# Building the attention mask per batch, by a product on GpSimd and a conversion on VectorE

### What does this kernel compute?

```python
def _look_around(x, pad_value):                       # previous window and own window, 64 keys each
    padded = jnp.pad(x, pad_width, constant_values=pad_value)
    return jnp.concatenate([padded[:, :-1], padded[:, 1:]], axis=2)

def _local_attention(q, k, v, mask):                  # mask: B x 512 keys
    bq = (q * scale).reshape(b * h, nw, W, d)         # W = 64, nw = 8, 16 heads of 16
    bk, bv = _look_around(k...), _look_around(v...)
    causal = bq_t[..., :, None] >= bq_k[..., None, :]
    valid = (bq_k != -1)[..., None, :]
    kmask = _look_around(mask.reshape(b, nw, W), False)
    full_mask = causal & valid & kmask
    sim = jnp.where(full_mask, jnp.einsum('bnid,bnjd->bnij', bq, bk), jnp.finfo(sim.dtype).min)
    return jnp.einsum('bnij,bnjd->bnid', jax.nn.softmax(sim, axis=-1), bv)

x = x + tanh(g_xattn[0]) * xattn(_layernorm(x), ctx_1024, ctx_1024, mask, W_q, ..., b_o)
x = x + tanh(g_ffn[0]) * moe(_layernorm(x), gate_w, w1, w2)   # top-1 of 16 experts, capacity 160, gelu, F = 1024
```

### What does the change do?

The keys of a batch are now turned into 1 or 0 on GpSimd, with a pad of 64 zeros ahead of them, and multiplied by a constant causal pattern of ones and zeros (two products of 128 x 512, one for even and one for odd windows) into one of two tiles `mask_next`. VectorE converts the product into 0 or 1e30 in a single tile `mask_now` (128 x 1024 elements, `mask_set_of`). The conversion for batch 0 stands where the keys were converted before; the others stand in batches 0, 1 and 2, ahead of the first `low_of` of the next batch, and VectorE waits for its own result. On GpSimd the masks of batches 0 and 1 stay where they were; those of batches 2 and 3 are built behind `norm` 11 of batches 0 and 1.

```diff
--- before.py
+++ after.py
@@ -80,6 +80,7 @@
         idle_rows = sb("idle_rows", [P, 512], BF16)
         head_mask = sb("head_mask", [P, HG])
         parity_mask = sb("parity_mask", [P, 2])
+        causal = sb("causal", [P, 2 * WINDOW], BF16)
         before = sb("before", [P, P], BF16)
         ones = sb("ones", [P, P], BF16)
         ones_f = sb("ones_f", [P, 1])
@@ -101,8 +102,9 @@
         bias_o = sb("bias_o", [P, D])
         bias_og = sb("bias_og", [P, D])
         mask_u8 = sb("mask_u8", [P, B, S], mask.dtype)
-        key_masked = sb("key_masked", [P, B, S], BF16)
-        masks = [sb(f"masks{i}", [P, 2, NW // 2, 2 * WINDOW], BF16) for i in range(B)]
+        key_valid = sb("key_valid", [P, WINDOW + S], BF16)
+        mask_next = [sb(f"mask_next{i}", [P, 2, NW // 2, 2 * WINDOW], BF16) for i in range(2)]
+        mask_now = sb("mask_now", [P, 2, NW // 2, 2 * WINDOW], BF16)
 
         w_raw = sb("w_raw", [P, 4, KD, D])
         gate_raw = sb("gate_raw", [E, D])
@@ -201,7 +203,7 @@
         idle_ready = sem("idle_ready")
         const_step, consts_ready, empty_ready = sem("const_step"), sem("consts_ready"), sem("empty_ready")
         parity_ready, scale_ready = sem("parity_ready"), sem("scale_ready")
-        keys_masked, mask_step, mask_ready = sem("keys_masked"), sem("mask_step"), sem("mask_ready")
+        mask_step, mask_ready, mask_set = sem("mask_step"), sem("mask_ready"), sem("mask_set")
         tanh_ready, bias_ready = sem("tanh_ready"), sem("bias_ready")
         pads_ready = sem("pads_ready")
         wT_ready, wT_taken = sem("wT_ready"), [sem(f"wT_taken_{w}") for w in "qkvog"]
@@ -459,6 +461,7 @@
         def _(pool):
             pool.memset(idle_rows[:], 0.0).then_inc(idle_ready, 1)
             pool.memset(ident[:], 0.0)
+            pool.memset(causal[:], 1.0)
             pool.memset(before[:], 1.0)
             pool.memset(minus_half[:], -0.5)
             pool.memset(eps[:], EPS)
@@ -474,8 +477,12 @@
                                pattern=[[HD, HG]], channel_multiplier=-1).then_inc(const_step, 1)
             pool.affine_select(out=before[:], in_=before[:], compare_op=ALU.is_ge, fill=0.0, base=-1,
                                pattern=[[1, P]], channel_multiplier=-1)
-            for filled in masks:
-                pool.memset(filled[:, 0, 0, 0:WINDOW], MASKED).then_inc(mask_step, 1)
+            for h in range(2):
+                q = slice(h * WINDOW, (h + 1) * WINDOW)
+                pool.affine_select(out=causal[q, WINDOW:], in_=causal[q, WINDOW:], compare_op=ALU.is_ge, fill=0.0,
+                                   base=0, pattern=[[-1, WINDOW]], channel_multiplier=1).then_inc(const_step, 1)
+                pool.wait_ge(const_step, 4 + h)
+            pool.memset(key_valid[:, 0:WINDOW], 0.0)
             pool.memset(kT[:, :, 0:WINDOW], 0.0).then_inc(pads_ready, 1)
             pool.memset(v_shift[0:WINDOW, 0:1, :], 0.0).then_inc(pads_ready, 1)
             pool.memset(empty_row[:, 0:ROW - 1], 0.0).then_inc(empty_ready, 1)
@@ -517,19 +524,20 @@
                                        ).then_inc(shift_ready, 1)
 
             def mask_of(n):
-                flat = masks[n][:].rearrange("p e w k -> p e (w k)")
-                pool.wait_ge(keys_masked, min(n, 1) + 1)
-                pool.tensor_copy(flat[:, 0, WINDOW:], key_masked[:, n, 0:S - WINDOW]).then_inc(mask_step, 1)
-                pool.tensor_copy(flat[:, 1], key_masked[:, n]).then_inc(mask_step, 1)
-                pool.wait_ge(mask_step, B + 2 * n + 2)
-                for h in range(2):
-                    q = slice(h * WINDOW, (h + 1) * WINDOW)
-                    for e in range(2):
-                        pool.affine_select(out=masks[n][q, e, :, WINDOW:], in_=masks[n][q, e, :, WINDOW:],
-                                           compare_op=ALU.is_ge, fill=MASKED, base=0,
-                                           pattern=[[0, NW // 2], [-1, WINDOW]], channel_multiplier=1
-                                           ).then_inc(mask_ready, 1)
-                    pool.wait_ge(mask_ready, value(n, 4, 2 * h + 2))
+                if not 0 <= n < B:
+                    return
+                if n == 0:
+                    pool.wait_ge(mask_in, 16)
+                if n > 1:
+
+                    pool.wait_ge(mask_set, n - 1)
+                pool.tensor_copy(key_valid[:, WINDOW:], mask_u8[:, n]).then_inc(mask_step, 1)
+                pool.wait_ge(mask_step, n + 1)
+                for e in range(2):
+                    keys = key_valid[:, e * WINDOW:e * WINDOW + S].rearrange("p (w k) -> p w k", k=2 * WINDOW)
+                    pool.tensor_tensor(mask_next[n % 2][:, e], keys,
+                                       causal[:].unsqueeze(1).to_broadcast([P, NW // 2, 2 * WINDOW]),
+                                       ALU.mult).then_inc(mask_ready, 1)
 
             def base_of(n):
                 if not 0 <= n < B:
@@ -603,17 +611,14 @@
                 norm(b, 7)
                 norm(b, 8)
                 x1_norm(b - 1, 1)
-                if b == 0:
-                    mask_of(2)
                 norm(b, 9)
                 x1_rstd_of(b - 1, 1)
                 x1_norm(b - 1, 2)
                 norm(b, 10)
                 scatter(b - 2, 3)
                 norm(b, 11)
+                mask_of(b + 2)
                 x1_norm(b - 1, 3)
-                if b == 0:
-                    mask_of(3)
                 norm(b, 12)
                 norm(b, 13)
                 weights(b - 1)
@@ -948,6 +953,15 @@
                 dve.transpose(ctxT[:, :, half * (S // 2):(half + 1) * (S // 2)].rearrange("p k (s r) -> p s k r", r=BLOCK),
                               ctx_blocks[:, blocks].rearrange("p s (r k) -> p s k r", k=KD)).then_inc(ctxT_turned, 1)
 
+            def mask_set_of(n):
+                if not 0 <= n < B:
+                    return
+                dve.wait_ge(mask_ready, value(n, 2, 2))
+                if n > 0:
+                    dve.wait_ge(scores_taken, value(n - 1, UNITS, UNITS))
+                dve.tensor_scalar(mask_now[:], mask_next[n % 2][:], -MASKED, MASKED, ALU.mult, ALU.add).then_inc(mask_set, 1)
+                dve.wait_ge(mask_set, n + 1)
+
             def take_v(n, m, ps):
                 if not 0 <= n < B:
                     return
@@ -964,8 +978,6 @@
                 if not 0 <= n < B:
                     return
                 _, w = window(n, i)
-                if i == 0:
-                    dve.wait_ge(mask_ready, value(n, 4, 4))
                 dve.wait_ge(scores_ready, value(n, CHUNKS, i // 4 + 1))
 
                 if i >= NP_:
@@ -975,7 +987,7 @@
                 dve.sem_inc(dve_waited, 1)
                 for j in range(PAIRS):
                     last = dve.tensor_tensor_reduce(
-                        probs[:, i % NP_, j], ps_scores[j][:, i % 4 * P:(i % 4 + 1) * P], masks[n][:, w % 2, w // 2],
+                        probs[:, i % NP_, j], ps_scores[j][:, i % 4 * P:(i % 4 + 1) * P], mask_now[:, w % 2, w // 2],
                         1.0, 3.0e38, ALU.add, ALU.min, low[:, i % NP_, j:j + 1])
                 last.then_inc(scores_taken, 1)
 
@@ -1182,9 +1194,7 @@
                 dve.tensor_scalar(bias_q[:, e], bias_qk_raw[:, 0], parity_mask[:, e:e + 1], -float(HD) ** -0.5,
                                   ALU.mult, ALU.mult).then_inc(scale_ready, 1)
             dve.wait_ge(consts_ready, 2)
-            dve.wait_ge(mask_in, 16)
-            dve.tensor_scalar(key_masked[:, 0], mask_u8[:, 0], -MASKED, MASKED, ALU.mult, ALU.add).then_inc(keys_masked, 1)
-            dve.tensor_scalar(key_masked[:, 1:B], mask_u8[:, 1:B], -MASKED, MASKED, ALU.mult, ALU.add).then_inc(keys_masked, 1)
+            mask_set_of(0)
             x_stats(1)
             for i in range(4):
                 low_of(0, i)
@@ -1249,6 +1259,7 @@
                 take_probsT(b, 8)
                 weights_of(b - 1)
                 take_att(b, 1)
+                mask_set_of(b + 1)
                 r_total_of(b, 13)
                 low_of(b + 1, 0)
                 low_of(b + 1, 1)
```

### What did one profiled run look like?

The page is one execution under the profiler, slowest core; times in us unless marked ns, Lnnn a source line. Parts: engine busy times, 40 slices in busy tenths (PEclk is TensorE's granted clock), DMA queues, the critical chain, the costliest instruction groups (busy, mean ns, idle before and its releaser), DMA issues.

```text
span 321.3 us, 8432 instructions
## 1 busy us (share of the span) xinstructions
PE 299.7 (93%) x2735; PEld 243.3 (76%) x2736; DVE 193.7 (60%) x950; ACT 174.0 (54%) x660; POOL 164.9 (51%) x217
## 2 busy tenths in 40 slices
PE   7868889999998999998998999999999999999994
PEld 3537656787767767776978789788988989898974
DVE  2688998999889977999873331513325160605133
ACT  3379999998999899989944212111111202111110
POOL 6467869596969777998867112121313121121222
PEclk9998999999999999999999999999999999999999
DMA  7860299316902291124034689698979797897900
GB/s 213 285 95 2 57 331 342 57 24 189 241 35 80 54 311 46 69 88 102 24 130 168 174 230 342 219 361 257 375 206 366 189 363 239 271 347 247 364 32 13
DMA packets 53222, 60.54 MB, mean 188 GB/s; under 512 B 21000, under 2 KB 46112, under 8 KB 51136
## 3 DMA queue, kind: packets, MB, share of 16 engines
q1 hardware_dynamic: 49728, 53.20, 53.4%
q0 software_dynamic: 2560, 6.25, 5.3%
q10 hardware_dynamic: 896, 0.61, 0.6%
HBM read 44.60 MB, written 14.19 MB: 183 GB/s over the span
## 4 chain that ended last, share of the span: by engine, by line
PE 67%; DVE 12%; POOL 7%; issue 6%; DMA 4%; ACT 2%; SPq 1%; POOLq 0%; DVEq 0%
PE bank L1791 19%; PE bank L1816 16%; PE bank L1510 5%; DVE probs L977 4%; PE bank L1841 4%; PE bank L1498 4%; PE bank L1546 3%; PE bank L1532 3%; POOL probs L547 3%; PE bank L1468 3%; PE bank L1454 3%; DMA w<-in_L_ffn_w_dram 2%; PE bank L1570 2%; PE bank L1802 1%; DMA x_all<-in_x_dram 1%
## 5 line engine op out<-in xcount | busy, mean ns | idle before, releaser
L730 ACT ACTIVATE probs<-probs,low 128x128 f32<-128x128 f32 x256 | 99.1, 399 | 2.1 <-DVE low L977 2.1
L547 POOL TENSOR_TENSOR probs<-probs,r_total 128x512 f32<-128x512 f32 x64 | 65.5, 1041 | 18.9 <-DVE r_total L986 18.6
L1791 PEld LDWEIGHTS bank<-xdT,w 128*128 128x128 f32 x480 | 66.5, 190 | 2.2 <-issue 1.6
L1791 PE MATMUL bank<-xdT,w 128*128 128x160 f32 x480 | 68.1, 300 | 0.0
L977 DVE CUSTOM_DVE_ANT_0 probs<-bank,masks 128x128 f32<-128x128 f32 x256 | 57.1, 284 | 5.0 <-issue 2.0
L730 ACT ACTIVATION_READ_ACCUMULATOR probs<-probs,low 128x1 f32 x256 | 50.9, 199 | 0.0
L898 ACT ACTIVATE w_raw<-bank 128x480 f32<-128x480 f32 (+1 forms) x24 | 12.5, 526 | 62.8 <-PE bank L1791 30.0
L663 POOL DMA_INDIRECT out_dram<-base,place x16 | 14.0, 874 | 59.5 <-DVE base L1353 38.0
L672 POOL DMA_INDIRECT out_dram<-base,place x16 | 15.7, 979 | 53.4 <-DVE place L1346 43.7
L898 ACT ACTIVATE x_all<-bank 128x480 f32<-128x480 f32 (+1 forms) x24 | 12.6, 526 | 52.3 <-PE bank L1791 32.2
L1510 PE MATMUL bank<-ident,probs 128*128 128x128 f32 x256 | 37.1, 278 | 3.6 <-ACT probsT L743 1.5
(11 more groups left out here) (155 smaller groups left out, 485.3 us busy)
## 6 DMA issues: line engine op xcount, KB each, us to landing
w<-in_L_ffn_w_dram SPq DMA_DIRECT2D x32, 1024.0 KB
expert_queue<-empty_row SPq DMA_DIRECT2D x1, 5140.0 KB, 18.5
q_blocks<-expert_queue SPq DMA_DIRECT2D x62, 40.0 KB
base<-expert_queue SPq DMA_DIRECT2D x16, 129.0 KB, 4.6
out_dram<-rows SPq DMA_DIRECT2D x4, 512.0 KB, 6.5
x_all<-in_x_dram SPq DMA_DIRECT2D x3, 512.0 KB, 7.1
ctx_blocks<-in_ctx_dram SPq DMA_DIRECT2D x12, 128.0 KB, 7.2
v_shift<-v SPq DMA_DIRECT2D x12, 128.0 KB, 2.4
```

What stands on the lines that cost most here:

```text
L547: pool.tensor_tensor(probs[:, i % NP_], probs[:, i % NP_], r_total[:, i % NP_].unsqueeze(2).to_broadcast([P, PAIRS, 2 * WINDOW]), ALU.mult ...
L730: last = act.activation(probs[:, i % NP_, j], probs[:, i % NP_, j], ACT.Exp, scale=-1.0, bias=low[:, i % NP_, j:j + 1], accum_out=total[:, ...
L1791: last = pe.matmul(ps_hidden[m][:, c * CAP:(c + 1) * CAP], w1_sb[i % 2][:, k, f * P:(f + 1) * P], xdT[i % 2][:, k], start=(k == 0), stop=( ...
```

### How fast was the old version?

| | before |
|---|---|
| time, median of 3 runs | 323.16 us (322.36 to 323.92) |
| profiled execution: its time / span | 323.16 us / 321.3 us |
| TensorE matmul busy | 299.7 us (93%) |
| VectorE busy | 193.7 us (60%) |
| ScalarE busy | 174.0 us (54%) |
| GpSimd busy | 164.9 us (51%) |
| 49 to 165 us: TensorE, VectorE, ScalarE, GpSimd busy | 111.2, 102.9, 109.3, 93.3 of 116 us |
| chain that ended last | PE 67%, DVE 12%, POOL 7%, issue 6%, DMA 4% |

### What happened to the run time?

New time over old: 1.0089, so slower.

| | before | after |
|---|---|---|
| time, median of 10 runs | 323.0 us (321.8 to 323.9) | 325.44 us (324.8 to 328.1) |
| ratio to before, 95% interval | | 1.0089 (1.006 to 1.0118) |
| profiled execution: its time / span | 323.16 / 321.3 us | 324.94 / 323.1 us |
| TensorE, VectorE, ScalarE, GpSimd busy | 299.7, 193.7, 174.0, 164.9 us | 299.4, 199.9, 174.3, 165.7 us |

What follows compares the result with a forecast made beforehand. It took VectorE to bound the kernel mostly up to about 49 us, then mostly TensorE. Start 0, GpSimd's moved mask about 0 and conversions summed to 0 to 0.5 us slower: 323.4 us, from 322.2 to 325.2 us.

Steps and rivals of the forecast that it cites:

- At the start nothing is gained or lost: Start of the kernel: two VectorE key instructions go, GpSimd's products end by 13 to 14 us, before the statistics; 0 us.
- A conversion takes at most 0.63 us, with its wait 0.8 us: VectorE, three later conversions: at most 0.63 us each plus about 0.15 us wait, 2.4 us at most together.
- Each conversion about fits into the idle time ahead of the next projection: VectorE, behind the next batch's first scores: idle 0.84 or 0.79 us takes each conversion; sum 0 to 0.5 us slower.
- GpSimd's extra mask in batch 1 is absorbed by its 3.21 us of idle time: GpSimd, batch 1: the moved mask pushes two normalisations by 2.7 us to 90.5 us, before the scatter; about 0.
- The way to the other side: Later batches: in-order engines don't recover 0.8 us per conversion, ScalarE passes it on; 2.4 us, 325.6 us; slower by over 0.5%: 0.18.

### Why was the prediction wrong?

The prediction said 323.4 us (322.2 to 325.2) and no change; the kernel took 325.44 us, 0.9% slower. **The main cause is VectorE's conversion for the last batch: it waits for GpSimd and takes 2.29 us at a place where VectorE had 0.84 us to spare. With that one conversion left out (the scores of batch 3 then use the mask of batch 2) the kernel takes 323.57 us, ratio 1.0015 (0.9989 to 1.0042) to the kernel before. The stretch of the chain that holds it, from TensorE's second output projection of batch 1 to the logits of batch 2, falls from 52.2 to 50.5 us, the length that it had before.** The second cause, about 0.8 us, is the mask that GpSimd now builds in batch 1: it pushes two of GpSimd's normalisations onto short instructions of VectorE. It lengthens the stretch of batch 1 (between the second output projections of batches 0 and 1), 36.75 us before, to 37.75 us.

- *At the start nothing is gained or lost: right.* The conversion ran at 12.71 us, ahead of the 14.20 us at which x had landed. The first scores were taken at 17.77 us, 17.81 us before. VectorE's small instructions beside GpSimd's products took 1.4 us longer than before, and the wait for x absorbed it.
- *A conversion takes at most 0.63 us, with its wait 0.8 us: this step failed.* As a bound on the instruction alone it holds: 0.43 us with GpSimd idle. But it was scaled from an instruction that no work of GpSimd held up, and carried over to places where GpSimd was at work. There the same instruction took 0.88, 1.08 and 2.29 us. A form that also reduces took 1.21 us wherever it stood, with GpSimd at work or not; put in for the last conversion alone, it cut the stretch by 1.06 us. So of the 2.29 us the larger part was a wait and not work. The kernel before had a sign of it, seen from the other side: the 0.95 us instruction on the keys began at 11.66 us, GpSimd's copy 0.16 us later, and that copy took 1.22 us, where the same one took 0.57 us later on:

```profile
11.82 1.22 POOL L522 COPY masks<-key_masked 128x448 bf16<-128x448 bf16 x1 [3.42 <-DVE key_masked L1186]
...
18.03 0.57 POOL L522 COPY masks<-key_masked 128x448 bf16<-128x448 bf16 x1
```

- *Each conversion about fits into the idle time ahead of the next projection: right twice, wrong the third time.* In batch 0 the 0.88 us cost nothing (13.85 us between the two projections before and after). In batch 1, where 0.84 us were idle, 1.08 us cost at most 0.2 us: with all three conversions left out the stretch was still 0.79 us longer than before, against 1.00 us. In batch 2, 2.29 us less 0.84 us of slack leaves 1.45 us of the 1.67 us that the stretch grew by. The rest is on VectorE beside it: the reciprocal behind the conversion and the first score instruction began 0.15 us later than the conversion's own length gives, and the eight score instructions took 1.83 us (125.50 to 127.33 us) in place of 1.67 us.
- *GpSimd's extra mask in batch 1 is absorbed by its 3.21 us of idle time: right for GpSimd and TensorE, and still wrong in the sum.* The normalisations ended at 90.18 us (90.5 us forecast; 90.9 us without the lead of 0.74 us that this execution had from batch 0), ahead of TensorE's need at 92.39 us. The mask itself took 3.1 us of GpSimd beside a conversion, and not 2.7 us. But that idle time was also when VectorE ran its short slot computation undisturbed. With the normalisations there, a 0.16 us instruction took 1.03 us, and with the conversions gone the one ahead of it (`seen<-seen,seen_add`) took 1.00 us in place of 0.17 us. With the mask put back into batch 0 both were short again and the stretch of batch 1 was 36.70 us, 36.75 us before.
- *The way to the other side, 2.4 us more and 325.6 us, because ScalarE gets the scores late each time: near in size by luck, wrong in cause.* It shared the loss out evenly, 0.8 us to each conversion. The runs give it as about 0, 0.2 and 1.7 us, and 0.8 us to GpSimd's move.

The Trainium skill, page SBUF — State Buffer, section Who interferes with whom, says that VectorE and GpSimd share one pair of ports, that a copy or tensor_scalar in a two-port mode needs the pair and is blocked while GpSimd holds it, but not the form of tensor_scalar that also writes out its accumulator. The traces agree on both: 0.43 to 2.29 us for the plain form in the changed kernel, 1.21 to 1.22 us in every place for the other. The same section says that a VectorE instruction with two inputs in SBUF contends with a GpSimd instruction that reads SBUF; the 1.00 us of `seen<-seen,seen_add` in place of 0.17 us agrees.

What stays open is the early part of the kernel. With all conversions in the reducing form, the kernel gained less (ratio 1.0071) than its two stretches say (0.86 + 0.72 = 1.6 us above the kernel before, or 1.0049). In its profiled execution another 1.25 us came before these stretches, where TensorE's clock was at its lower level for 6.8 us in place of 3.4 us; with the masks moved back as well it was 6.8 us again. Whether this form at the start brings that about was not tried. Nor was a plain conversion for the last batch at a moment when GpSimd is idle, which by its 0.43 us would fit into the 0.84 us.

### What carries over to other kernels?

Before an instruction is added to VectorE, look at what GpSimd does in the same microseconds, and not only at VectorE's own slack: a duration read where GpSimd was idle, or was the one that waited, is a lower bound. Likewise, idle time of GpSimd isn't free to fill: what VectorE does in it may be what ran short because of it. Where GpSimd can't be kept away, a form of the instruction that is slower alone can be faster in place, here 1.21 us against 2.29 us.

### What did the hardware show that was not expected?

- A waiting conversion does not always get in between two instructions of GpSimd. At 49.74 and 84.88 us it began inside the first of two products, ran between them (it took 0.88 and 1.08 us, and the two products 2.45 us in place of 2.27 us). At 122.98 us it passed the boundary at 123.96 us and ended only after the next instruction had; in the kernel with the masks in batch 0 it did the same (2.33 us). The kind of boundary alone doesn't decide it: in that kernel the conversion for batch 2 began at 84.15 us inside the same kind of instruction of GpSimd, which ended at 84.38 us with the same kind behind it, and got in (0.50 us). Why was not tried.
- Equal work was 0.66 us apart before any of the change mattered. In both kernels TensorE stood idle 2.69 us before the scores at 23.9 us, and then the granted clock was at its lower level, 1.2 GHz, for 3.4 us. Before, it had fallen by 24 us (0.50 in the slice from 24 to 25 us); after, it fell within that slice (0.81), so that these scores took 1.47 us against 2.09 us. The kernel after was 0.74 us ahead by the second output projection of batch 0, 0.66 us of it for this, and such a lead has to be taken out before two traces are compared by their spans.
- With the masks in batch 0, five of twelve executions had a mean granted clock of 0.982 to 0.984 and took 326.5 to 327.7 us; the other seven took 323.1 to 325.2 us. In the profiled one the clock fell behind the stretch in which TensorE was 1.16 us of 2 us busy (125 to 127 us). So a wait on VectorE may cost more than its length by way of TensorE's clock, but this is not shown: in the changed kernel TensorE was busy for 0.76 us from 125 to 127 us and for 1.40 us of the 2 us after it, and the granted clock stayed at 1.00.
